# Attention and expert block on one core: who splits the value tiles into two 16-bit parts

## The chip, the cores and the metric

One core of one Trainium2 chip runs the whole block. The metric is the device time of one execution in microseconds (us); three executions of the kernel before took 1038.29, 1038.40 and 1039.34 us, so its median is 1038.4 us. The inputs are two sequences of 1024 tokens with 256 features each, 16 heads of 128, and 8 experts of rank 128.

## The reference

What matters of it, shortened:

```
h  = layernorm(x) * (1 + ca) + sa
q, k, v = h W_Q[h] + b_Q, h W_K[h] + b_K, h W_V[h] + b_V        # per head
attn    = softmax(causal(q k^T / sqrt(128)))
x  = x + ga * (sum over heads of (attn v) W_O[h] + b_O)
h  = layernorm(x) * (1 + cb) + sb
x  = x + gb * sum over experts of combine[:, e] * (h Wa[e] Wb[e])     # top 2 of 8
```

The products are kept near float32 accuracy: an operand is split into a coarse part (`hi`) and the rest (`lo`), and one product is three matmuls, hi*hi, hi*lo and lo*hi (lines 790 to 792). For attention times values the parts are 16-bit floats.

## The kernel before

The program has three blocks: `prepare` (first normalisation, first weights), `attend` and `experts`. The change is in `attend`.

`attend` runs over 8 pairs of heads. The first and the last pair are written out; the six between them are one loop (`Fori`) on each engine. A pair has four **units** u = 0 to 3 (batch = u // 2, head of the pair = u % 2), and a unit has eight **steps** q = 0 to 7, one for each tile of 128 queries. This text writes (u, q) for a step. A tile (u, q) of queries passes these stations:

- PE makes the scores of the tile two steps ahead (`score`, line 797). It waits until the exponential of the tile two before has emptied that half of `s_tile`.
- DVE adds the causal mask and takes the row maximum (`maximum`, lines 1068 to 1075), ACT the exponential (`exponential`, line 963), DVE the reciprocal of the row sum (`invert`, line 1081).
- POOL writes the coarse 16-bit half of the probabilities (`half_hi`, line 682) and a scaled reciprocal (line 684). DVE writes the fine half (`half_lo`, line 1120), the only DVE instruction of the steady loop with two large inputs in SBUF.
- SP issues two transposing DMAs for the tile (line 646), one for each half, into `pT`.
- PE multiplies `pT` with the values (`attend_values`, line 850) when the tiles 0 to 3 (first half of the queries, c = 0, at step 5) or 4 to 7 (c = 1, at step 4 of the next unit) have landed.

Between these, each step carries "pieces" from the tables `PIECES_EVEN` and `PIECES_ODD` (line 38): projections of queries and keys for the next unit (`proj`), attention output (`z`), output projection (`wo`, even units) and **values** (`v`, odd units, at steps 0, 1, 6 and 7). A values piece makes two tiles of 128 tokens by 256 columns in one PSUM bank, 512 columns in all. `bank_free` (line 577) keeps PE from writing the bank again until the semaphore in `LEFT` (line 574) says that it has been emptied. There are 4 values pieces for each batch in each pair, 64 in all; unit 1 makes those of batch 1, unit 3 those of batch 0 of the next pair.

A values piece is emptied in two steps: ACT writes the coarse 16-bit part (`hi_values`, line 975, instruction at 977), then DVE reads the bank again and writes the rest (`lo_values`, line 1102, instruction at 1105). DVE runs it between `invert` and `half_lo` of the same step.

POOL also splits the raw weights (`split_weights`, lines 704 and 706: those of the output at (1, 0), of the values at (2, 0), of queries and keys at (3, 0)) and adds the output projections to `acc` (`add_projected`, line 692). In the last pair POOL and DVE already lead over to the experts (`towards_experts`): residual sums, statistics, the first guess of the reciprocal root, centering, at the steps in the tables of line 616. The residual needs `x_first`, a part of x loaded again.

## Time and profile before

| what | value |
|---|---|
| median of 3 runs | 1038.4 us |
| profiled execution, its own time | 1038.75 us |
| its span | 1036.3 us |
| PE busy | 938.3 us (91%) |
| PE weight loads busy | 742.0 us (72%) |
| DVE busy | 822.2 us (79%) |
| ACT busy | 484.5 us (47%) |
| POOL busy | 533.2 us (51%) |

The profile is one execution. Its own time stands 2.4 us above its span and 0.35 us above the median. Busy shares are averages over `prepare` (until about 25 us), `attend` (until about 915 us) and `experts`. Which engine sets the pace of a stretch is seen from the idle time of PE in it and from what ended that idle time. Taken from one start of `half_hi` on tile (u, 0) to the next, units 0 to 3 of the loop take 27.7 to 29.6, 24.7, 26.6 and 26.6 us; a late pair, 517.0 to 622.9 us, takes 105.9 us.

### The profile page before, as it was taken

The page shows a single profiled execution, that of the slowest core. Times are in us where ns is not written, and L with a number is a line of the kernel's source. Part 1 is how long each engine was busy: PE and PEld are TensorE (multiplying, and loading weights), DVE is VectorE, ACT ScalarE, POOL GpSimd, SP SyncE. Part 2 cuts the span into 40 slices and gives each one's busy share as a digit, 9 for nine tenths or more (in the row PEclk, how much of TensorE's full clock was granted, in tenths as well). Part 3 has the DMA queues.
Part 4 walks back from the last instruction along what each step waited for, and adds up shares of the span by engine and source line. Part 5 has one row for each costly group of instructions (what it writes and reads, how often), then busy time and mean ns, then how long its engine had stood idle before and what let it go on. Part 6 is the DMA issues. An engine that isn't in the chain of part 4 may idle for free. (4 is left out here: it accounts for less than half of the span.)

```text
span 1036.3 us, 20025 instructions
## 1 busy us (share of the span) xinstructions
PE 938.3 (91%) x5441; PEld 742.0 (72%) x5441; DVE 822.2 (79%) x2178; ACT 484.5 (47%) x953; POOL 533.2 (51%) x723
## 2 busy tenths in 40 slices
PE   6889998999999999998999899989998996888997
PEld 5777776776777777776777677767776775667886
DVE  7698887887788778887888688878878889768676
ACT  2465554544454445454554455545544444333432
POOL 2156645564555455554646455645564557345534
PEclk9899999999999999999999999999999998799999
DMA  5255455546444445445444544454447553520001
GB/s 173 58 90 94 89 131 93 92 92 125 96 91 92 89 113 100 87 86 123 97 86 91 126 95 92 85 125 91 92 91 137 124 93 72 90 71 1 22 21 41
DMA packets 322100, 94.79 MB, mean 91 GB/s; under 512 B 312432, under 2 KB 318704, under 8 KB 321904
## 3 DMA queue, kind: packets, MB, share of 16 engines
q1 hardware_dynamic: 322032, 94.08, 43.9%
q8 instruction: 19, 0.31, 0.1%
q14 instruction: 49, 0.40, 0.1%
HBM read 16.42 MB, written 2.10 MB: 18 GB/s over the span
## 5 line engine op out<-in xcount | busy, mean ns | idle before, releaser
L682 POOL TENSOR_SCALAR halves<-probs,inv_sum 128x128 f16<-128x128 f32 (+7 forms) x256 | 216.1, 844 | 401.9 <-issue 237.6
L963 ACT ACTIVATE probs<-s_tile,neg_max 128x128 f32<-128x128 f32 (+7 forms) x256 | 189.3, 739 | 218.3 <-DVE neg_max L1075 217.6
L1120 DVE SCALAR_TENSOR_TENSOR halves<-probs,inv_scaled,halves 128x128 f16<-128x128 f32 (+7 forms) x256 | 245.1, 958 | 8.9 <-POOL inv_scaled L684 8.6
L790 PE MATMUL s_tile<-k_hi,q_hi 128*128 128x512 f32 (+3 forms) x384 | 140.4, 366 | 24.7 <-ACT probs L963 24.2
L1071 DVE TENSOR_REDUCE m_rest<-s_tile 128x1 f32<-128x128 f32 (+6 forms) x224 | 153.1, 683 | 0.0
L790 PE MATMUL z_bank<-pT,v_hi 128*128 128x512 f16 (+3 forms) x384 | 127.1, 331 | 12.2 <-DMA pT<-halves 6.2
L791 PE MATMUL s_tile<-k_lo,q_hi 128*128 128x512 f32 (+3 forms) x384 | 134.6, 351 | 0.0
L792 PE MATMUL s_tile<-k_hi,q_lo 128*128 128x512 f32 (+3 forms) x384 | 133.9, 349 | 0.0
L1068 DVE CUSTOM_DVE_ANT_0 s_tile<-s_tile,mask 128x128 f32<-128x128 f32 x256 | 74.5, 291 | 68.1 <-PE s_tile L792 57.8
L791 PE MATMUL z_bank<-pT,v_hi 128*128 128x512 f16 (+3 forms) x384 | 126.7, 330 | 0.0
L790 PE MATMUL p_bank<-h_hi,w_qkv_hi 128*128 128x512 f32 x256 | 106.3, 415 | 20.1 <-POOL w_qkv_lo L706 10.2
L792 PE MATMUL z_bank<-pT,v_lo 128*128 128x512 f16 (+3 forms) x384 | 123.5, 330 | 0.0
L790 PEld LDWEIGHTS s_tile<-k_hi,q_hi 128*128 128x128 f32 x384 | 73.9, 193 | 44.8 <-ACT probs L963 35.9
L791 PE MATMUL p_bank<-h_lo,w_qkv_hi 128*128 128x512 f32 x256 | 102.1, 399 | 0.0
L792 PE MATMUL p_bank<-h_hi,w_qkv_lo 128*128 128x512 f32 x256 | 101.7, 397 | 0.0
L692 POOL TENSOR_TENSOR acc<-acc,projected 128x512 f32<-128x512 f32 x60 | 93.2, 1553 | 0.0
L684 POOL TENSOR_SCALAR inv_scaled<-inv_sum 128x1 f32<-128x1 f32 x256 | 91.4, 357 | 0.0
L790 PE MATMUL p_bank<-w_o_hi,z_hi 128*128 128x256 f32 x256 | 76.8, 300 | 7.8 <-DVE z_lo L1128 7.6
L791 PEld LDWEIGHTS s_tile<-k_lo,q_hi 128*128 128x128 f32 x384 | 74.2, 193 | 8.5
L792 PEld LDWEIGHTS s_tile<-k_hi,q_lo 128*128 128x128 f32 x384 | 73.7, 192 | 8.3
L972 ACT ACTIVATE q_hi<-p_bank,biases 128x512 fp32r<-128x512 f32 x64 | 44.1, 689 | 75.4 <-issue 56.6
L790 PE MATMUL p_bank<-w_qkv_hi,h_hi 128*128 128x256 f32 x256 | 74.6, 292 | 3.5 <-DVE q_lo L1099 3.0
(227 smaller groups left out, 2161.1 us busy)
## 6 DMA issues: line engine op xcount, KB each, us to landing
pT<-halves SPq DMA_TRANSPOSE x512, 2.6
raw<-in_wqkv SPq DMA_DIRECT2D x7, 768.0 KB, 4.9
raw<-in_wo SPq DMA_DIRECT2D x8, 256.0 KB, 2.8
out<-acc SPq DMA_DIRECT2D x3, 512.0 KB, 3.0
acc<-in_x SPq DMA_DIRECT2D x2, 512.0 KB, 5.1
wm<-in_wmod SPq DMA_DIRECT2D x1, 1024.0 KB, 9.1
acc<-in_x SPq DMA_DIRECT2D x1, 1024.0 KB, 11.4
x_first<-in_x SPq DMA_DIRECT2D x1, 1024.0 KB, 6.8
```

What stands on the lines that cost most here:

```text
L682: pool.tensor_scalar(halves[s][:, 0, 0:q + 1, :], probs[s][:, 0:(q + 1) * P].rearrange("p (k n) -> p k n", n=P), inv_sum[:, s:s + 1], P_SC ...
L684: pool.tensor_scalar(inv_scaled[:, s:s + 1], inv_sum[:, s:s + 1], P_SCALE, None, ALU.mult).then_inc(S["inv_scaled"], 1)
L692: pool.tensor_tensor(dst, dst, projected[k % 2][:, :], ALU.add).then_inc(S["wo_added"], 1)
L790: mm(dst, a[0], b[0], start=start, stop=False)
L791: mm(dst, a[0], b[1], start=False, stop=False)
L792: return mm(dst, a[1], b[0], start=False, stop=stop)
L963: nc.scalar.activation(probs[s][:, 0:w], s_tiles[q % 2][:, 0:w], ACT.Exp, bias=neg_max[:, s:s + 1], scale=SCALE, accum_out=row_sum[:, s:s ...
L972: nc.scalar.activation(dst[0][:, :], bank[:, :], ACT.Identity, bias=bias_of(kind, i, u % 2)).then_inc(S["proj_hi"], 1)
L1068: v.tensor_tensor_reduce(out=diag, in0=diag, in1=mask[:, :], scale=1.0, scalar=-3e38, op0=ALU.add, op1=ALU.max, accum_out=m_diag[:, s:s + ...
L1071: v.tensor_reduce(out=m_rest[:, s:s + 1], in_=t[:, 0:q * P], axis=AX.X, op=ALU.max).then_inc(S["partial_max"], 1)
L1120: v.scalar_tensor_tensor(out=halves[s][:, 1, 0:q + 1, :], in0=probs[s][:, 0:(q + 1) * P].rearrange("p (k n) -> p k n", n=P), scalar=inv_sc ...
```

## The change

ACT now empties a values piece in one pass: it writes the scaled values as float32 into `v_out`, one of two buffers that lie in the first four rows of `x_first` (`take_values`). That frees the bank: `LEFT["v"]` is `v_out` instead of `v_lo`. DVE's instruction is gone. POOL reads the buffer twice (`halve_values`): a cast gives the coarse 16-bit part, a subtraction the rest. It does so one step later: for the pieces of steps 0, 1 and 6 at steps 1, 2 and 7 of the same unit, for that of step 7 at step 0 of the next unit, each time behind the `half_hi` of that step.

Since `x_first` is now in use until the last values are split, its load in the last pair moves from the head of the pair to behind step (2, 1), and waits for the last `v_lo`. The tables of the residual, the statistics, the guess and the centering move by up to two steps.

```diff
+        v_out = [x_first[:, 2 * n:2 * n + 2, :].rearrange("p t n -> p (t n)") for n in range(2)]
...
-        LEFT = {"proj": S["proj_lo"], "v": S["v_lo"], "wo": S["wo_out"],
+        LEFT = {"proj": S["proj_lo"], "v": S["v_out"], "wo": S["wo_out"],
...
-        RESIDUAL_AT = [(2, 3), (2, 4), (2, 7), (3, 1)]
-        STATS_AT = [(2, 5), (2, 6), (3, 1), (3, 2)]
-        GUESS_AT = [(2, 7), (3, 3)]
-        CENTER_AT = [(3, 0), (3, 4)]
+        RESIDUAL_AT = [(2, 5), (2, 6), (2, 7), (3, 1)]
+        STATS_AT = [(2, 6), (2, 7), (3, 1), (3, 2)]
+        GUESS_AT = [(3, 0), (3, 3)]
+        CENTER_AT = [(3, 1), (3, 4)]
...
+                            if last and (u, q) == (2, 1):
+                                sp.wait_ge(S["v_lo"], v_to(PAIRS - 1, 1, 3))
+                                sp.dma_start(x_first, g["x"].rearrange("b (t p) d -> p (b t) d", p=P)[:, 0:QT, :]).then_inc(S["x_first_in"], 16)
...
-                sp.dma_start(x_first, g["x"].rearrange("b (t p) d -> p (b t) d", p=P)[:, 0:QT, :]).then_inc(S["x_first_in"], 16)
...
+                def halve_values(i, b, k):
+
+                    hi, lo = [x[:, 2 * k:2 * k + 2, :].rearrange("p t n -> p (t n)") for x in vals[b]]
+                    wait_apart(pool, pool_spare, (S["v_out"], v_to(i, b, k)), (S["z_psum"], z_to(i - 1, 2 * b + 1, 1)))
+                    pool.tensor_copy(hi, v_out[k % 2]).then_inc(S["v_hi"], 1)
+                    wait(pool, S["v_hi"], v_to(i, b, k))
+                    pool.tensor_tensor(lo, v_out[k % 2], hi, ALU.subtract).then_inc(S["v_lo"], 1)
...
+                        for k, at in enumerate(V_AT):
+                            for n, b in ((1, 1), (3, 0)):
+                                if not (last and n == 3) and (u, q) == (n, at + 1):
+                                    halve_values(i + (n == 3), b, k)
+                                if (u, q) == (2, at - QT + 1) and n == 1:
+                                    halve_values(i, 1, k)
+                                if not first and (u, q) == (0, at - QT + 1) and n == 3:
+                                    halve_values(i, 0, k)
...
-                def hi_values(bank, i, b, k):
-                    wait_apart(act, act_spare, (S["v_psum"], v_to(i, b, k)), (S["z_psum"], z_to(i - 1, 2 * b + 1, 1)))
-                    nc.scalar.activation(vals[b][0][:, 2 * k:2 * k + 2, :].rearrange("p t n -> p (t n)"), bank[:, :],
-                                         ACT.Copy, scale=v_scale[:, bass.ds(i, 1)]).then_inc(S["v_hi"], 1)
+                def take_values(bank, i, b, k):
+                    wait_apart(act, act_spare, (S["v_psum"], v_to(i, b, k)), (S["v_lo"], v_to(i, b, k) - 2))
+                    nc.scalar.activation(v_out[k % 2], bank[:, :], ACT.Copy, scale=v_scale[:, bass.ds(i, 1)]).then_inc(S["v_out"], 1)
...
-                def lo_values(bank, i, b, k):
-                    hi, lo = [x[:, 2 * k:2 * k + 2, :].rearrange("p t n -> p (t n)") for x in vals[b]]
-                    wait(dve, S["v_hi"], v_to(i, b, k))
-                    v.scalar_tensor_tensor(out=lo, in0=bank[:, :], scalar=v_scale[:, bass.ds(i, 1)], in1=hi,
-                                           op0=ALU.mult, op1=ALU.subtract).then_inc(S["v_lo"], 1)
```

Before the first pair the four pieces of batch 0 are handled in the same way, and PE waits there for `v_out` where it waited for `v_lo`.

**POOL, loop body, steps (1, 0) to (1, 4).** The tile of width 128(q+1) in `halves` is the one for step q. Before:

```order
L706 TENSOR_TENSOR w_o_lo<-raw,w_o_hi 128x512 [waits w_hi]
L92 ISA
L682 TENSOR_SCALAR halves<-probs,inv_sum 128x256 [waits landed1,inv_ready,mask_ready]
L684 TENSOR_SCALAR inv_scaled<-inv_sum 128x1
L692 TENSOR_TENSOR acc<-acc,projected 128x512 [waits wo_out,acc_set]
L92 ISA
L682 TENSOR_SCALAR halves<-probs,inv_sum 128x384 [waits landed2,inv_ready,mask_ready]
L684 TENSOR_SCALAR inv_scaled<-inv_sum 128x1
L92 ISA
L682 TENSOR_SCALAR halves<-probs,inv_sum 128x512 [waits landed3,inv_ready,mask_ready]
L684 TENSOR_SCALAR inv_scaled<-inv_sum 128x1
```

With the change, from the tile of width 384 on:

```order
L685 TENSOR_SCALAR halves<-probs,inv_sum 128x384 [waits landed2,inv_ready,mask_ready]
L687 TENSOR_SCALAR inv_scaled<-inv_sum 128x1
L92 ISA
L701 CAST v_hi<-x_first 128x512 [waits z_psum,v_out,mask_ready]
L703 TENSOR_TENSOR v_lo<-x_first,v_hi 128x512 [waits v_hi]
L92 ISA
L685 TENSOR_SCALAR halves<-probs,inv_sum 128x512 [waits landed3,inv_ready,mask_ready]
L687 TENSOR_SCALAR inv_scaled<-inv_sum 128x1
L92 ISA
L701 CAST v_hi<-x_first 128x512 [waits z_psum,v_out,mask_ready]
L703 TENSOR_TENSOR v_lo<-x_first,v_hi 128x512 [waits v_hi]
L92 ISA
```

A cast and a subtraction now stand ahead of the coarse halves of tiles 3 and 4. Unit 3 has the same rows behind the splits of the query and key weights.

**DVE, end of the loop body, step (3, 7), and its jump back.** Before:

```order
L1081 RECIPROCAL inv_sum<-row_sum 128x1 [waits exp_done]
L1099 SCALAR_TENSOR_TENSOR q_lo<-p_bank,biases,q_hi 128x512 [waits proj_hi]
L1105 SCALAR_TENSOR_TENSOR v_lo<-p_bank,v_scale,v_hi 128x512 [waits v_hi]
L1120 SCALAR_TENSOR_TENSOR halves<-probs,inv_scaled,halves 128x1024 [waits inv_scaled,half_hi]
L1247 UNCONDITIONAL_BRANCH
```

With the change:

```order
L1104 RECIPROCAL inv_sum<-row_sum 128x1 [waits exp_done]
L1122 SCALAR_TENSOR_TENSOR q_lo<-p_bank,biases,q_hi 128x512 [waits proj_hi]
L1137 SCALAR_TENSOR_TENSOR halves<-probs,inv_scaled,halves 128x1024 [waits inv_scaled,half_hi]
L1260 UNCONDITIONAL_BRANCH
```

Nothing stands between the fine part of the queries and `half_lo` any more.

**SP, last pair, steps (2, 1) to (2, 2).** With the change:

```order
L647 DMA_TRANSPOSE pT<-halves 128x2x128 [waits half_hi]
L647 DMA_TRANSPOSE pT<-halves 128x2x128 [waits half_lo]
L660 DMA x_first<-in_x 128x8x256 [waits v_lo]
L647 DMA_TRANSPOSE pT<-halves 128x3x128 [waits half_hi]
L647 DMA_TRANSPOSE pT<-halves 128x3x128 [waits half_lo]
```

The load stood ahead of all transposes of that pair; now those of tiles 2 and 3 of unit 2 are issued behind it.

## Rows read from the trace of the kernel before

**Rows 1.** The page's first section: busy us, share of the span, instructions, by engine.

```profile
PE 938.3 (91%) x5441; PEld 742.0 (72%) x5441; DVE 822.2 (79%) x2178; ACT 484.5 (47%) x953; POOL 533.2 (51%) x723
```

**Rows 2.** One pair: length; busy us of PE, PEld, DVE, ACT, POOL; clock, DMA.

```profile
517.00:622.90 105.90, 98.77 (x581) 76.70 (x580) 85.66 (x227) 52.51 (x105) 56.80 (x81) 1.00 0.49 99
```

**Rows 3.** Waits of PE in that pair: total us, times, longest us.

```profile
PE s_tile L790 <- ACT probs L963: 3.1, 2, 2.4
PE p_bank L790 <- POOL w_qkv_lo L706: 1.4, 1, 1.4
PE p_bank L790 <- DVE v_lo L1105: 1.0, 2, 0.5
```

**Rows 4.** DVE's subtraction: busy us, mean ns, idle before it; durations min/median/max.

```profile
L1105 DVE SCALAR_TENSOR_TENSOR v_lo<-p_bank,v_scale,v_hi 128x512 f16<-128x512 f32 x64 | 47.6, 744 | 20.6 <-ACT v_hi L977 20.5
...
L1105 DVE SCALAR_TENSOR_TENSOR v_lo<-p_bank,v_scale,v_hi x64: 729/750/753, 33.7 to 838.3; 128x512 f16<-128x512 f32 x64
```

**Rows 5.** POOL groups by shape, same columns.

```profile
L692 POOL TENSOR_TENSOR acc<-acc,projected 128x512 f32<-128x512 f32 x60 | 93.2, 1553 | 0.0
...
L706 POOL TENSOR_TENSOR w_qkv_lo<-raw,w_qkv_hi 128x512 fp32r<-128x512 f32 x21 | 27.0, 1285 | 1.7
...
L704 POOL CAST w_qkv_hi<-raw 128x512 fp32r<-128x512 f32 x21 | 13.3, 632 | 0.4
```

**Rows 6.** DVE in order of time (start us, us), end of a loop body.

```profile
571.36 0.75 DVE L1105 SCALAR_TENSOR_TENSOR v_lo<-p_bank,v_scale,v_hi 128x512 f16<-128x512 f32 x1 [0.65 <-ACT v_hi L977]
572.02 1.28 DVE L1120 SCALAR_TENSOR_TENSOR halves<-probs,inv_scaled,halves 128x1024 f16<-128x1024 f32 x1
575.39 0.30 DVE L1068 CUSTOM_DVE_ANT_0 s_tile<-s_tile,mask 128x128 f32<-128x128 f32 x1 [2.09 <-issue]
```

**Rows 7.** PE at the same place.

```profile
577.11 0.50 PE L790 MATMUL s_tile<-k_hi,q_hi 128*128 128x512 f32 x1 [2.44 <-ACT probs L963]
```

**Rows 8.** One form of `half_lo` on DVE, with POOL idle and with POOL busy.

```profile
576.35 0.35 DVE L1120 SCALAR_TENSOR_TENSOR halves<-probs,inv_scaled,halves 128x128 f16<-128x128 f32 x1
...
602.18 0.98 DVE L1120 SCALAR_TENSOR_TENSOR halves<-probs,inv_scaled,halves 128x128 f16<-128x128 f32 x1
```

**Rows 9.** POOL in order of time, unit 1.

```profile
601.72 1.30 POOL L706 TENSOR_TENSOR w_o_lo<-raw,w_o_hi 128x512 fp32r<-128x512 f32 x1
...
604.93 0.76 POOL L682 TENSOR_SCALAR halves<-probs,inv_sum 128x384 f16<-128x384 f32 x1
...
606.52 0.69 POOL L682 TENSOR_SCALAR halves<-probs,inv_sum 128x512 f16<-128x512 f32 x1 [0.65 <-issue]
```

**Rows 10.** DVE in order of time, unit 1: `half_lo` of tiles 2 and 3.

```profile
606.96 0.66 DVE L1120 SCALAR_TENSOR_TENSOR halves<-probs,inv_scaled,halves 128x384 f16<-128x384 f32 x1
...
609.49 0.89 DVE L1120 SCALAR_TENSOR_TENSOR halves<-probs,inv_scaled,halves 128x512 f16<-128x512 f32 x1
```

**Rows 11.** PE in order of time: first product of `attend_values`, units 1 and 2.

```profile
614.37 0.39 PE L790 MATMUL z_bank<-pT,v_hi 128*128 128x512 f16 x1
...
640.54 0.38 PE L790 MATMUL z_bank<-pT,v_hi 128*128 128x512 f16 x1 [0.18 <-issue]
```

**Rows 12.** The same product in unit 3 of the second pair, held by its transposes.

```profile
214.48 0.38 PE L790 MATMUL z_bank<-pT,v_hi 128*128 128x512 f16 x1 [0.41 <-DMA pT<-halves]
```

**Rows 13.** DVE: `half_lo` of tile 3 ahead of the products in Rows 12 and, in unit 2, Rows 11.

```profile
210.29 0.93 DVE L1120 SCALAR_TENSOR_TENSOR halves<-probs,inv_scaled,halves 128x512 f16<-128x512 f32 x1
...
636.59 0.93 DVE L1120 SCALAR_TENSOR_TENSOR halves<-probs,inv_scaled,halves 128x512 f16<-128x512 f32 x1
```

**Rows 14.** The page's DMA issues: KB each, median us from issue to landing.

```profile
pT<-halves SPq DMA_TRANSPOSE x512, 2.6
...
x_first<-in_x SPq DMA_DIRECT2D x1, 1024.0 KB, 6.8
```

**Rows 15.** POOL, last pair: the first guess of the reciprocal root.

```profile
866.84 1.09 POOL L761 TENSOR_TENSOR rstd<-var,power 128x4 f32<-128x4 f32 x1
```

**Rows 16.** PE, last pair: first transpose for the experts.

```profile
873.48 1.09 PE L887 MATMUL p_bank<-ident,xn_first 128*128 128x128 f32 x4 [4.92 <-DVE xn_first L1169]
```

More of the change, by code:

```diff
@@ L518, in attend @@
                  "half_hi", "half_lo", "wv_squares", "norm_psum", "v_bound", "bound_chain", "z_psum", "z_hi", "z_lo",
-                 "proj_psum", "proj_hi", "proj_lo", "v_psum", "v_hi", "v_lo", "wo_psum", "wo_out", "wo_added", "wo_last")
+                 "proj_psum", "proj_hi", "proj_lo", "v_psum", "v_out", "v_hi", "v_lo", "wo_psum", "wo_out", "wo_added", "wo_last")
         S = {n: sem(n) for n in names}
@@ L692, in add_projected @@
                     pool.tensor_tensor(dst, dst, projected[k % 2][:, :], ALU.add).then_inc(S["wo_added"], 1)
+                def halve_values(i, b, k):
[4 more added lines that the diff above has]
+                    pool.tensor_tensor(lo, v_out[k % 2], hi, ALU.subtract).then_inc(S["v_lo"], 1)
+                V_AT = [at for at, what, _ in PIECES_ODD if what == "v"]
                 WO_AT = [at for at, what, _ in PIECES_EVEN if what == "wo"]
@@ L775, in _ @@
                                    base=0, pattern=[[-1, P]], channel_multiplier=1).then_inc(S["mask_ready"], 1)
+                for k in range(2):
+                    halve_values(0, 0, k)
                 half_hi(0, 0, 0)
+                for k in range(2, 4):
+                    halve_values(0, 0, k)
                 pair(0, True, False)
@@ L937, in _ @@
                 for k in range(2, 4):
-                    pe.wait_ge(S["v_lo"], k - 1)
+                    pe.wait_ge(S["v_out"], k - 1)
                     first_projection(k)
@@ L1014, in hi_h2 @@
                                          scale=mod[:, 2, c, 0:1], bias=mod[:, 3, c, 0:1]).then_inc(S["h2_full"], 1)
-                TAKE = {"proj": hi_projection, "v": hi_values, "z": hi_z, "h1": hi_h1, "h2": hi_h2, "wo": take_projected}
+                TAKE = {"proj": hi_projection, "v": take_values, "z": hi_z, "h1": hi_h1, "h2": hi_h2, "wo": take_projected}
                 def pair(i, first, last):
@@ L1042, in _ @@
                 for k in range(2):
-                    hi_values(p_bank[k % 2], 0, 0, k)
+                    take_values(p_bank[k % 2], 0, 0, k)
                 exponential(0, 0, 0)
@@ L1047, in _ @@
                 for k in range(2, 4):
-                    hi_values(p_bank[k % 2], 0, 0, k)
+                    take_values(p_bank[k % 2], 0, 0, k)
                 pair(0, True, False)
@@ L1210, in _ @@
                 TAKE = {"router": lambda bank, i, b, n: take_routed(logits_in(bank), n), "proj": lo_projection,
-                        "v": lo_values, "wo": add_projected, "z": lo_z, "h1": lo_h1, "h2": lo_h2}
+                        "wo": add_projected, "z": lo_z, "h1": lo_h1, "h2": lo_h2}
                 def pair(i, first, last):
@@ L1221, in pair @@
                         for n, what, k in pieces:
-                            if what != "wo" or last and u == UNITS - 1:
+                            if what in TAKE and (what != "wo" or last and u == UNITS - 1):
                                 TAKE[what](bank_of(n, k), *target(i, u, what, k), k)
@@ L1235, in _ @@
                     lo_h1(None, 0, 0, EARLY + k)
-                for k in range(2):
-                    lo_values(p_bank[k % 2], 0, 0, k)
                 dve.wait_ge(S["mask_ready"], 1)
@@ L1243, in _ @@
                     lo_projection(p_bank[k % 2], 0, 0, k)
-                for k in range(2, 4):
-                    lo_values(p_bank[k % 2], 0, 0, k)
                 pair(0, True, False)
```

## The prediction

> **What bounds the kernel now.** I read the page's busy shares first [rows 1], then the windows of one pair [rows 2], then who ends PE's idle time [rows 3]. PE is busy 91% of the span, in a steady pair 98.8 of 105.9 us, at the full clock. So PE sets the pace, and no change of another engine can win more than the 7.1 us for which PE idles in a pair. In that pair those gaps are few and repeat: one of 2.4 and one of 0.7 us for an exponential [rows 3, 7], 1.4 us for POOL's weight split, two of about 0.5 us for `v_lo`, and some for fine parts of z and q. DVE is close behind, 85.7 of 105.9 us. POOL has 56.8, so 49 us free. The question is therefore not whether POOL has room for the work but whether it has room at the places to which it goes.
>
> **What is removed.** 64 subtractions of 744 ns on DVE, 47.6 us [rows 4], 6.0 us a pair. DVE also waited 20.5 us for ACT's coarse part ahead of them. ACT's 64 instructions stay, one for one, from the same bank and with as many elements, and write float32; I cost that at nothing, since ACT is under half busy. PE gets its bank back after ACT, not after DVE.
>
> **What is added.** 64 casts and 64 subtractions on POOL. The nearest rows are the weight splits, equal in width: 632 and 1285 ns [rows 5]. The subtraction has one 16-bit input and output, which no row shows; its bounds are 1285 ns and the 1553 ns of the 512-wide sum. I take 1.9 us for a piece (at most 2.2 us), 123 us in all. POOL goes from 533 to about 656 us, 63% of the span.
>
> **The price that the busy times don't show** is a lock between DVE and POOL. `half_lo` of a 128-wide tile takes 0.35 us with POOL idle, but 0.98 us when it starts inside POOL's 1.30 us split [rows 8, 9]: it ends 0.14 us after the split does. It was blocked to the end of it, not slowed in proportion. The removed `v_lo` reads one input from PSUM and one from SBUF; its 64 durations lie between 729 and 753 ns, whatever POOL did [rows 4]. So the change removes work that never met the lock and adds 128 instructions that take it. The Trainium skill (SBUF — State Buffer, Who interferes with whom) states this as an exclusive lock, held for a whole instruction, between GpSimd and a VectorE instruction with two SBUF inputs. By that rule the waits below stand; without it they would be nothing and the sum would come out as the first rival. The trace agrees with the rule, by the 0.98 us.
>
> **Walk through one pair**, each place in time units of the rows (all later times shift with what is gained before):
>
> 1. *Loop edge, (3, 7) to (0, 0).* DVE waits 0.65 us for ACT's `v_hi`, subtracts, writes `half_lo`, jumps back, and 2.09 us pass before its next instruction [rows 6]. PE has nothing to do for 2.44 us there [rows 7]. Without `v_lo`, `half_lo` starts at about 570.7 and not 572.0: 1.3 us earlier, all of it in PE's gap. In unit 0 the piece of step 7 is split on POOL behind `half_hi` of tile 1, and I find each `half_lo` then delayed by 0.1 to 0.5 us of lock, mostly where DVE waited for PE or ACT. I keep 1.2 us. The loop has five such edges: **-6.0 us**. The two boundaries outside the loop have no jump back and no such gap: I put -0.2 us.
> 2. *Unit 1.* POOL is through with tile 2 at 605.9 [rows 9]. The first split runs to 607.85. `half_lo` of tile 2 wants to start at 606.96 [rows 10] and ends at 608.25, not 607.6. POOL's tile 3 follows, then the second split, 609.15 to 611.1. `half_lo` of tile 3 ends at 611.65, not 610.38: 1.3 us late. PE needs its transpose at 614.37 [rows 11]. How much slack is there? Where PE waits for just that transpose, it starts 3.3 us after `half_lo` ended (210.29 + 0.93 to 214.48) [rows 12, 13]; the DMA itself takes 2.6 us [rows 14]. Here 3.99 us were left, so 0.7 us of slack, and PE loses about 0.5 us. In eight pairs: **+4.0 us**. DVE catches up behind it, where it waits for scores.
> 3. *Unit 1 to 2.* The bank wait of 0.54 us goes. POOL splits the piece of step 6, then the value weights, then `half_hi` of tile 1, which is ready 1.1 us later than before. DVE, whose `half_lo` of (1, 7) is 1.4 us earlier, gives nearly all of that back waiting for it. The exponential that held PE for 0.7 us comes in time. But the next product of probabilities and values in unit 2 already starts as soon as its transpose lands, 3.02 us after `half_lo` (637.52 to 640.54) [rows 11, 13], and that `half_lo` comes only 0.3 us earlier. So of 1.25 us on offer 0.3 us stay: eight times, **-2.4 us**.
> 4. *Unit 3.* Here POOL first splits the query and key weights for 4 us; PE's 1.4 us wait on them stays [rows 3]. Then the same rows as in unit 1 follow, and I take the same 0.5 us. Seven times: **+3.5 us**. The 0.5 us for the bank at step 6 falls into item 1's gap and is not counted twice.
>
> Sum over the pairs: -6.2 + 4.0 - 2.4 + 3.5 = -1.1 us.
>
> **Ends.** At the head, DVE's four subtractions stand before the first maxima; two of them delay scores, and POOL is idle there: -0.7 us. In the last pair, the centering goes from step (3, 0) to (3, 1). PE already waits 4.92 us for it at its first transpose for the experts [rows 16]. The guess, done at 866.84 now [rows 15], comes behind a residual, a `half_hi` and a sum, at about 871.5; the transposes start near 876.4, 2.9 us later, of which DVE, by doing the maxima first, gives back about 1: **+2.0 us**. The load of `x_first`, 1 MB and 6.8 us [rows 14], leaves the head of the last pair, where it runs ahead of the transposes of unit 0, and comes in front of two transposes of unit 2. What it costs there it costs now in unit 0: I put the two against each other, within 2 us either way.
>
> Total: -1.1 - 0.7 + 2.0 = +0.2 us against the profiled execution's 1038.75, or **1038.6 us** against the median of 1038.4. A measurement of this kernel can tell about 0.2% from no change, 2.1 us. My forecast is thus that gains and locks cancel; its own range, with +-0.3 us for each of some fifteen places, is 1033 to 1044.
>
> **Rivals.**
>
> *The lock does not reach PE.* If POOL's splits fall where DVE waits, or the transposes have more slack than I read, items 2 and 4 cost nothing and item 3 gives its 1.25 us: five edges 6.6, eight times 1.25 = 10, head 0.7, tail +2: -15.3, so 1023 us. For it: DVE loses 8.6 us of work and waiting in each pair (6.0 + 2.6) [rows 4], and PE's `v_lo` waits are plain in the trace. Against it: the slack of 0.7 us or none [rows 11 to 13].
>
> *The transposes of tile 3 are late in full* (slower). The place is `half_lo` of (1, 3) and (3, 3), the price 1.25 us each if the slack is gone, as it is in unit 2 now: 15 x 1.25 = 18.8 instead of 7.5, and with nothing left of item 3 another 2.4: 1038.6 + 13.7 = 1052 us. It decides once a split takes 0.4 us more than 1.9, or once a transpose needs 3.7 us. For it: the upper bound of POOL's price. POOL needs 1.9 us for what DVE does in 0.74 [rows 4, 5]. The Trainium skill (GPSIMD Engine Reference, Engine selection) advises VectorE for elementwise work on two inputs and would thus lean to this rival.
>
> *POOL's own jump back becomes the bound.* POOL now works to 573.9 before its jump. At DVE's 2.1 us it is back at 576.0, 1.0 us behind the reciprocal that it needs; DVE then loses some of item 1. If its jump costs 3.5 us, item 1 is gone and the time is 1044 us.
>
> *The change does little*, because POOL and DVE shift together and each gap closes on another: within 2 us of before, for other reasons than the sum.
>
> **How the numbers follow.** Forecast (cancel) 0.40, of which 0.20 within 2.1 us, 0.10 on either side; lock hidden 0.27; transposes late in full 0.18; POOL's jump 0.09; little happens 0.06. Faster by over 0.2%: 0.10 + 0.27 = 0.37, plus 0.02 of the jump case = 0.39. Within: 0.20 + 0.06 = 0.26. Slower: 0.10 + 0.18 + 0.07 = 0.35. The range reaches to the first two rivals, with 1 in 10 left out on each side: 1022 to 1052 us.
>
> **What would show it.** In the profile after: no DVE wait on `v_hi`; 64 POOL casts of 0.6 and 64 subtractions of 1.3 us; DVE busy near 822 - 48 + the lock; the mean of `half_lo` at 256, 384 and 512 wide up by 0.2 to 0.6 us. PE's 2.44 us gap at the loop edge should be about 1.2, the 0.5 and 0.7 us gaps gone, and new waits of 0.5 us "on DMA pT" stand ahead of the products of c = 0 in units 1 and 3. PE's wait at the first expert transpose should be 5 to 8 us. If the units after are shorter than 28.0, 24.7, 26.6, 26.6 us by 0.5 us or more in units 1 and 2, the lock was hidden; if unit 1 or 3 is longer by over 1 us, the second rival holds.

## The result, and the profile after

The changed kernel takes **1034.12 us** (median of 15 runs, 1030.14 to 1036.92), the kernel before beside it 1040.61 us (15 runs, 1037.57 to 1048.83). The ratio is 0.9927 with a 95% interval of 0.9905 to 0.9948: 7.6 us faster, between 5.4 and 9.9. The profiled execution of the changed kernel took 1034.97 us, with a span of 1033.2. The forecast was no change, 1038.6 us, in a range of 1022 to 1052. The time lies inside that range, but the kernel became faster, clear of the noise, and the sum had said that it would not.

The busy shares first, as in [rows 1].

```profile
PE 936.6 (91%) x5441; PEld 739.0 (72%) x5441; DVE 809.6 (78%) x2114; ACT 481.6 (47%) x953; POOL 658.8 (64%) x851
```

POOL does 125.6 us more, near the 123 forecast. DVE does only 12.6 us less, though 47.6 us of subtraction left it [rows 4]: 35 us came back, because the profile counts an instruction that stands behind POOL as busy: `half_lo` is up by 19.4 us in all (245.1 to 264.5), two small instructions of the values' scale by 10 (below); the rest is spread.

Next the windows of one pair, cut at the start of each unit (columns as in [rows 2]: PE, PEld, DVE, ACT, POOL busy, clock, DMA).

```profile
565.60:670.00 104.40, 98.79 (x580) 76.27 (x579) 83.68 (x219) 52.14 (x106) 72.69 (x97) 1.00 0.50 101
565.60:592.10 26.50, 24.82 (x145) 19.10 (x145) 19.14 (x54) 12.96 (x27) 16.39 (x22) 1.00 0.59 130
592.10:616.70 24.60, 24.38 (x145) 18.88 (x145) 20.91 (x54) 12.86 (x27) 18.31 (x24) 1.00 0.49 96
616.70:643.50 26.80, 24.80 (x148) 19.27 (x147) 22.74 (x60) 13.41 (x28) 17.88 (x24) 1.00 0.45 88
643.50:670.00 26.50, 24.80 (x147) 19.02 (x145) 20.90 (x54) 12.91 (x27) 20.10 (x27) 1.00 0.46 89
```

The units were 28.0, 24.7, 26.6 and 26.5 us before. All of the gain of a steady pair, 105.9 to 104.4 us, is in unit 0. At the loop edge DVE's `half_lo` of (3, 7) starts 0.4 us into unit 0, 1.8 before, and DVE's next instruction behind the jump back now waits 2.0 us for scores from PE, where before the profile showed 2.09 us of "issue" and no wait [rows 6]. DVE no longer holds PE up there by its jump. Who ended PE's waits there (against [rows 3]):

```profile
PE z_bank L814 <- DMA pT<-halves: 1.7, 1, 1.7
PE p_bank L814 <- POOL w_qkv_lo L718: 1.4, 1, 1.4
PE p_bank L814 <- DVE q_lo L1122: 1.1, 4, 0.3
PE s_tile L814 <- ACT probs L987: 0.9, 1, 0.9
```

The exponentials fell from 3.1 to 0.9 us, and the two waits for `v_lo` are gone. In their place stands one wait of 1.7 us for a transpose, and it is in unit 2, not in units 1 and 3 where the forecast had put two of 0.5 us. Last, POOL's new groups:

```profile
L703 POOL TENSOR_TENSOR v_lo<-x_first,v_hi 128x512 f16<-128x512 f32 x64 | 78.1, 1220 | 5.5
L701 POOL CAST v_hi<-x_first 128x512 f16<-128x512 f32 x64 | 51.4, 804 | 8.0 <-ACT x_first L1001 8.0
```

The subtraction is a little cheaper than I took it (1220 ns for 1285), the cast dearer (804 for 632). The cast takes 0.61 us undisturbed, but 1.66 us where it starts 0.08 us behind DVE's 1.28 us `half_lo` of a 1024-wide tile: the lock works in both directions.

The whole span, from the starts of the pairs (POOL's first `half_hi` in each), in us:

| | start of pair 0 | pair 0 | 1 | 2 | 3 | 4 | 5 | 6 | start of the last pair to the end |
|---|---|---|---|---|---|---|---|---|---|
| before | 37.1 | 107.1 | 105.7 | 107.0 | 107.5 | 105.8 | 105.8 | 105.8 | 254.4 |
| after | 37.6 | 106.9 | 107.9 | 104.4 | 104.4 | 104.4 | 104.4 | 104.3 | 258.9 |

Three facts need an explanation: 1.5 us less in each of pairs 2 to 6; in pairs 1 to 3 another 1 to 2 us, of either sign; and 4.5 us more at the end. My theory before the experiments: the gain is the loop edge alone, one of four pieces brings it, the other three bring nothing, unit 2 is held by the lock, and the later tables cost the end. The rival for each is said in its expectation.

### The profile page after: what moved, and what is told of

Its sections match the earlier page's. It is cut to its first block and busy times, and to the rows that moved or that the text cites. A ratio compares the mean times of both kernels' runs of the same rounds, so it can differ in the third digit from the quotient of the medians.

```text
span 1033.2 us, 20161 instructions
## 1 busy us (share of the span) xinstructions
PE 936.6 (91%) x5441; PEld 739.0 (72%) x5441; DVE 809.6 (78%) x2114; ACT 481.6 (47%) x953; POOL 658.8 (64%) x851
## 5 line engine op out<-in xcount | busy, mean ns | idle before, releaser
L685 POOL TENSOR_SCALAR halves<-probs,inv_sum 128x128 f16<-128x128 f32 (+7 forms) x256 | 222.8, 870 | 256.2 <-issue 171.4
L1137 DVE SCALAR_TENSOR_TENSOR halves<-probs,inv_scaled,halves 128x128 f16<-128x128 f32 (+7 forms) x256 | 264.5, 1033 | 45.3 <-POOL inv_scaled L687 45.0
L814 PE MATMUL s_tile<-k_hi,q_hi 128*128 128x512 f32 (+3 forms) x384 | 139.5, 363 | 13.7 <-ACT probs L987 13.2
L814 PE MATMUL p_bank<-h_hi,w_qkv_hi 128*128 128x512 f32 x256 | 104.2, 407 | 15.0 <-POOL w_qkv_lo L718 10.0
L814 PEld LDWEIGHTS z_bank<-pT,v_hi 128*128 128x128 f16 x384 | 37.8, 98 | 67.5 <-issue 40.4
L687 POOL TENSOR_SCALAR inv_scaled<-inv_sum 128x1 f32<-128x1 f32 x256 | 84.9, 332 | 0.0
L703 POOL TENSOR_TENSOR v_lo<-x_first,v_hi 128x512 f16<-128x512 f32 x64 | 78.1, 1220 | 5.5
```

What stands on the lines that cost most here:

```text
L685: pool.tensor_scalar(halves[s][:, 0, 0:q + 1, :], probs[s][:, 0:(q + 1) * P].rearrange("p (k n) -> p k n", n=P), inv_sum[:, s:s + 1], P_SC ...
L687: pool.tensor_scalar(inv_scaled[:, s:s + 1], inv_sum[:, s:s + 1], P_SCALE, None, ALU.mult).then_inc(S["inv_scaled"], 1)
L703: pool.tensor_tensor(lo, v_out[k % 2], hi, ALU.subtract).then_inc(S["v_lo"], 1)
L814: mm(dst, a[0], b[0], start=start, stop=False)
L1137: v.scalar_tensor_tensor(out=halves[s][:, 1, 0:q + 1, :], in0=probs[s][:, 0:(q + 1) * P].rearrange("p (k n) -> p k n", n=P), scalar=inv_sc ...
```

## Experiments

Twelve kernels, three groups of four, each group on one chip with its own runs of the kernel before. Ratios are to these, with 95% intervals.

### Which piece brings the gain: only_3 and only_012

In both, `ON_POOL` names the pieces that ACT copies to SBUF as float32 and POOL splits; the others are split out of PSUM by ACT and DVE as before, with semaphores of their own.

```diff
+        ON_POOL = [3]          # only_3;  [0, 1, 2] in only_012
...
                 def halve_values(i, b, k):
+                    if k not in ON_POOL:
+                        return
...
                 def take_values(bank, i, b, k):
+                    if k not in ON_POOL:
+                        nc.scalar.activation(vals[b][0][:, 2 * k:2 * k + 2, :]..., bank[:, :], ACT.Copy, ...)
+                        return
...
+                def lo_values(bank, i, b, k):
+                    if k in ON_POOL:
+                        return
```

> Only the piece of step 7 (the one at the loop edge and at the end of unit 1) goes through ScalarE's float32 copy and GpSimd's split; the other three pieces of a sequence are split by VectorE out of PSUM as before. The tables at the end are the changed kernel's. Theory A (the gain of the changed kernel is the loop edge: VectorE free 1.3 us earlier before its jump back): steady pairs 104.4 to 104.9 us, as in the changed kernel, and a time within 2 us of it, 1032 to 1036. Rival B (the gain is spread over all pieces, a quarter each): steady pairs 105.4 to 105.6, and with the dearer end 1040 to 1043 us.

> The complement: the pieces of steps 4, 5 and 6 go through ScalarE's copy and GpSimd, that of step 7 is split by VectorE as before. Theory A: PE's 2.4 us gap at the loop edge stays, steady pairs 105.4 to 105.9 us, time 1040 to 1044 us with the dearer end. Rival B (three quarters of the gain): pairs 104.8, time 1035 to 1037.

**only_3**: 1026.8 us, ratio 0.9874 (0.9851 to 0.9897), 13.1 us faster than before. **only_012**: 1040.47 us, ratio 1.0007 (0.9989 to 1.0024), no difference. Piece 3 brings the gain and the other three do not, as theory A has it, and rival B is out; but one piece alone brings more than four, which neither foresaw. (Pieces 0 to 2 stand at steps 0, 1 and 6; the "4, 5 and 6" of the expectation is a slip.) And one sentence of theory A failed in only_012: PE's 2.4 us at the loop edge did not stay. It fell to 1.2 to 1.6 us. DVE no longer waits for ACT before `v_lo` there, so that `half_lo` starts 0.5 us earlier; it takes 2.15 us beside POOL's subtraction, but DVE's next instruction follows its end by 0.5 to 0.9 us and not by 2.1. Why the jump costs less there is open. A new wait of 1.1 to 1.7 us for a transpose, later in unit 0, took most of the gain back. So only_012 shows that the three pieces bring no net gain, not that they leave the edge alone. The pair of only_3, then the changed kernel's units beside it:

```profile
557.71:661.01 103.30, 98.66 (x580) 76.65 (x579) 84.72 (x225) 52.50 (x105) 61.48 (x84) 1.00 0.51 102
```

| steady pair, us | unit 0 | 1 | 2 | 3 | pair |
|---|---|---|---|---|---|
| before | 28.0 | 24.7 | 26.6 | 26.5 | 105.8 |
| after | 26.5 | 24.6 | 26.8 | 26.5 | 104.4 |
| only_3 | 26.6 | 24.7 | 25.6 | 26.5 | 103.3 |
| only_012 | 27.6 to 27.9 | 24.6 | 26.6 | 26.5 | 105.3 to 105.5 |

So with piece 3 alone unit 2 too is shorter, by 1.0 us, which the changed kernel loses again. (In the last pair of only_3's loop unit 2 takes 26.1 us; why is seen further down.)

### The end: before_new_tail

```diff
-        RESIDUAL_AT = [(2, 3), (2, 4), (2, 7), (3, 1)]
+        RESIDUAL_AT = [(2, 5), (2, 6), (2, 7), (3, 1)]
...
-        CENTER_AT = [(3, 0), (3, 4)]
+        CENTER_AT = [(3, 1), (3, 4)]
...
+                            if last and (u, q) == (2, 1):
+                                sp.wait_ge(S["v_lo"], v_to(PAIRS - 1, 1, 3))
+                                sp.dma_start(x_first, ...)
```

> The kernel before with two things of the change alone: the load of x_first late in the last pair, and the later steps of residual, statistics, guess and centering. The values are split by VectorE as before. Theory A (these tables and the late load make the end dearer): slower than before by 3 to 5 us, all of it behind the start of the last pair. Rival B (the dearer end of the changed kernel comes from GpSimd's pieces or the lock): within 1.5 us of before.

1043.86 us, ratio 1.0032 (1.0007 to 1.0058): 3.3 us slower, between 0.7 and 6.0, as theory A has it. PE's first transpose for the experts waits 6.67 us here, against 4.92 in [rows 16], and 6.65 in the changed kernel, whose row is:

```profile
868.86 1.09 PE L911 MATMUL p_bank<-ident,xn_first 128*128 128x128 f32 x4 [6.65 <-DVE xn_first L1186]
```

In the changed kernel it stands 94.5 us behind the start of the last pair, 91.6 before: 2.9 us later. The profiled execution of before_new_tail shows almost none of the loss (254.9 us behind the last pair's start against 254.4); but at 1038.14 us it is the fastest of its twelve runs, so here the timed runs decide. The last part of one execution scatters by several us, as a later run shows.

### Unit 2: w_late and acc_late

```diff
# w_late
-                        if (u, q) == (2, 0) and not last:
+                        if (u, q) == (2, 4) and not last:
                             split_weights(raw_qkv[:, 2, :], w_of(2), wsplit_to(i, 1))
# acc_late
-                            if (u, q) in ((2, at + 1), (3, at - QT + 1)):
+                            if (u, q) in ((2, at + (3 if at < 2 else 1)), (3, at - QT + 1)):
                                 add_projected(i, 0, k)
```

> The changed kernel with GpSimd's split of the value weights at step (2, 4) instead of (2, 0), so that it no longer stands ahead of half_hi and inv_scaled at the start of unit 2. Theory A (the 1.7 us for which PE waits for a transpose in unit 2 comes from VectorE standing behind GpSimd there): that wait falls to 0.5 us or less, pairs 103.2 to 103.6, time 1025 to 1029 us. Rival B (the weights are then late, or the lock moves to another half_lo): pairs 104 to 105, within 3 us of the changed kernel, with a new wait for w_qkv_lo or pT.

**w_late**: 1029.24 us, ratio 0.9903 (0.9878 to 0.9927), unit 2 26.1 us, pair 103.6. The wait for the transpose fell from 1.70 to 0.96 us, not to 0.5: between the two theories. What was left had another cause. In DVE's order of time in unit 2 of the changed kernel stand two tiny instructions, of 128x1 and 128x2 elements:

```profile
625.75 0.90 DVE L256 SCALAR_TENSOR_TENSOR size_of<-size_of,h_bound 128x1 f32<-128x1 f32 x1
...
627.44 1.29 DVE L263 TENSOR_SCALAR biases<-biases,v_scale  x1 [0.18 <-DVE v_scale L261]
628.77 0.62 DVE L1137 SCALAR_TENSOR_TENSOR halves<-probs,inv_scaled,halves 128x384 f16<-128x384 f32 x1
...
631.22 0.93 DVE L1137 SCALAR_TENSOR_TENSOR halves<-probs,inv_scaled,halves 128x512 f16<-128x512 f32 x1
```

and in POOL's, at the same times, two sums into `acc`:

```profile
625.35 1.28 POOL L695 TENSOR_TENSOR acc<-acc,projected 128x512 f32<-128x512 f32 x1
...
627.44 1.26 POOL L695 TENSOR_TENSOR acc<-acc,projected 128x512 f32<-128x512 f32 x1
```

`size_of` ends 0.02 us after the first sum, `biases` 0.03 us after the second. Before, they took 0.33 and 0.23 us. In the steady pairs of w_late they take 1.3 and 0.23 us, 0.7 us less together than in the changed kernel, which is about what the wait lost: moving the split of the weights moved the sums behind it. These instructions make the values' scale (`bound_values`), and `half_lo` of tiles 2 and 3, whose transposes PE then waits for, stand behind them in DVE's order.

> The changed kernel with two of GpSimd's sums into acc moved from steps (2, 1) and (2, 2) to (2, 3) and (2, 4), so that they no longer stand beside VectorE's small instructions that make the values' scale. Theory A (PE's 1.7 us wait for a transpose in unit 2 comes from these small instructions, which stood behind the sums: 0.90 us for one and 1.29 us for another that took 0.33 and 0.23 before): they take 0.2 to 0.4 us again, the wait falls to 0.8 us or less, pairs 103.4 to 103.8. Rival B (the wait comes from VectorE's late start in unit 2, behind the split of the value piece and the weights): the wait stays within 0.3 us of 1.7 and pairs within 0.3 us of 104.4.

**acc_late**: 1027.71 us, ratio 0.9866 (0.9833 to 0.9899), pair 103.1. The same instructions, and PE's product:

```profile
618.90 0.30 DVE L256 SCALAR_TENSOR_TENSOR size_of<-size_of,h_bound 128x1 f32<-128x1 f32 x1
...
619.99 0.23 DVE L263 TENSOR_SCALAR biases<-biases,v_scale  x1 [0.18 <-DVE v_scale L261]
...
622.70 0.93 DVE L1137 SCALAR_TENSOR_TENSOR halves<-probs,inv_scaled,halves 128x512 f16<-128x512 f32 x1
...
626.46 0.38 PE L814 MATMUL z_bank<-pT,v_hi 128*128 128x512 f16 x1 [0.19 <-issue]
```

Theory A holds: the wait is gone but for 0.2 us, and unit 2 takes 25.5 us instead of 26.8. Rival B is out for this wait: POOL's split of a value piece and of the weights at the start of unit 2 is where it was.

### The loop edge by itself: edge_only and unit1_only

Both put one piece of eight on POOL, out of the two that only_3 puts there.

```diff
+        def on_pool(b, k):
+            return (b, k) == (0, 3)          # edge_only;  (1, 3) in unit1_only
```

> One piece in eight goes through ScalarE's copy and GpSimd: the fourth of the even sequence, which stands at the loop edge, (3, 7) to (0, 0). All others are split by VectorE as before; the tables at the end are the changed kernel's. Theory A (two separate gains: 1.4 us in unit 0 from the loop edge, 1.0 us in unit 2 from the same piece at the end of unit 1): unit 0 at 26.6 us and unit 2 at 26.6 us as before, pairs 104.3 to 104.6, time 1033 to 1037 us. Rival B (the two are one: a shorter backlog of VectorE at one place carries to the other): units 0 and 2 both shorter, pairs 103.3 to 103.8, time 1026 to 1029 us.

> One piece in eight on GpSimd: the fourth of the odd sequence, which stands at the end of unit 1. All others are split by VectorE as before; later tables at the end. Theory A (a gain of its own in unit 2, since GpSimd's and VectorE's order at its start lets half_lo of tile 3 come 0.9 us earlier): unit 0 28.0 us as before, unit 2 25.6 to 26.1 us (26.1 if VectorE's scale instruction loses the lock to a sum, as in one run before this), pairs 104.8 to 105.5, time 1037 to 1042 us. Rival B (no gain without the piece at the loop edge): pairs 105.7 to 106.

**edge_only**: 1035.04 us, ratio 0.9939 (0.9913 to 0.9966), unit 0 26.5, unit 2 26.5, pair 104.3: theory A, two gains that are separate. This single piece gives 6.3 us (3.5 to 9.1) with the dearer end in it, nearly the whole result of the change.

**unit1_only**: 1043.95 us, ratio 1.0026 (1.0004 to 1.0047), slower, while I had put 1037 to 1042. Unit 2 did shrink to 25.6 us in every pair. But unit 0 took 27.5, 29.6, 31.0, 29.7 and 29.6 us in pairs 2 to 6. The windows of unit 0 in pair 4 and of unit 1 behind it:

```profile
462.62:492.60 29.98, 26.96 (x144) 21.04 (x142) 19.28 (x54) 12.41 (x27) 10.68 (x16) 0.89 0.49 110
492.60:517.26 24.66, 23.89 (x141) 18.37 (x141) 21.57 (x57) 13.01 (x26) 14.89 (x21) 1.00 0.49 96
```

The granted clock is 0.89 there: part of the unit ran at the lower level, 1.2 GHz, and PE was busy 27 us with work that takes it 25. PE had just stood idle for 2.44 us at the loop edge. (This profiled execution, 1049.33 us, is the slowest of the twelve; but the mean granted clock of all twelve is 0.965, against 0.974 in the 23 runs of the kernel before on the same chip, so the dips are not of this execution alone.) The kernel before shows the same twice, in pairs 2 and 3; here its unit 0 of pair 3, and of pair 5 without it:

```profile
356.97:386.52 29.55, 26.53 (x149) 20.79 (x148) 19.80 (x55) 13.02 (x27) 11.68 (x18) 0.94 0.51 116
570.21:598.20 27.99, 24.98 (x149) 19.59 (x148) 20.18 (x55) 13.06 (x27) 11.67 (x18) 1.00 0.55 123
```

I counted unit 0 of pairs 2 to 6 in all 14 profiles. In the four kernels with the long gap, 2.0 to 2.5 us (before, before_new_tail, before_acc_late, unit1_only), 8 of 20 ran with a dip, each 1.1 to 3 us. In the nine kernels where the gap is 1.0 us or less, none of 45; in only_012, where PE idles for at most 1.7 us, none of 5. Pair 1 is left out of this count, since its unit 0 has another idle time of PE in every kernel. It shows the same: of the twelve kernels where that idle time is 2.0 to 3.3 us ten dip behind it, of the two with 1.4 and 1.7 us neither. The changed kernel dips there (0.94, unit 0 29.4 us; 27.7 before, without a dip), which is its 2.1 us in the table. So closing the gap seems to gain more than its own length. That is an association over many units and not a controlled trial, and why unit1_only dips more often than the others is open.

### More work on POOL: twice

```diff
                     wait(pool, S["v_hi"], v_to(i, b, k))
+                    pool.tensor_tensor(lo, v_out[k % 2], hi, ALU.subtract).then_inc(S["v_once"], 1)
+                    wait(pool, S["v_once"], v_to(i, b, k))
                     pool.tensor_tensor(lo, v_out[k % 2], hi, ALU.subtract).then_inc(S["v_lo"], 1)
```

> The changed kernel with each of GpSimd's 64 subtractions done twice, 1.2 us more in each piece. Theory A (half_lo of tile 3 stands behind GpSimd's piece in units 1 and 3, and the transposes have only the slack that is left of 3.1 us after it): half_lo of tile 3 ends 1.0 to 1.3 us later still, PE waits 0.8 to 1.3 us for a transpose in each of units 1 and 3 and more in unit 2, pairs 107 to 109 us, time 1055 to 1070 us. Rival B (the lock only takes idle time of VectorE): pairs within 0.6 us of 104.4, time below 1040 us.

1049.22 us, ratio 1.0077 (1.0045 to 1.011), below theory A and above B. The pair is 105.9 us; units 1 and 3 grew by 0.4 us each, unit 2 by 0.8, and PE has no wait for a transpose in units 1 and 3. Why: `half_lo` of tile 3 in unit 1 ends 12.8 us into the unit, 0.1 us *earlier* than in the changed kernel. DVE in unit 1, then POOL:

```profile
613.35 1.00 DVE L1139 SCALAR_TENSOR_TENSOR halves<-probs,inv_scaled,halves 128x512 f16<-128x512 f32 x1
```

```profile
613.19 0.61 POOL L701 CAST v_hi<-x_first 128x512 f16<-128x512 f32 x1
613.89 1.47 POOL L703 TENSOR_TENSOR v_lo<-x_first,v_hi 128x512 f16<-128x512 f32 x1
```

POOL, later now, comes to its subtraction when DVE is already at work, and it is POOL that waits (1.47 us for 1.17). Adding work to a piece did not make `half_lo` wait longer; it moved who came first. The run says nothing about what 1.2 us of lateness would cost in units 1 and 3. Nor does it show what makes units 1 and 3 longer; that is open. In the two profiles the 16 us against the changed kernel are 3.8 in the head (pair 0 starts at 41.5 us), 8.5 in the pairs and 3.7 at the end.

### Putting the end back, and a control: only_3_old_tail, before_acc_late, only_3_old_acc, all_old_acc

The copies need only 2 KB of a partition each, so `x_first` can be loaded in two parts, and the tables of before can stay:

```diff
-        v_out = [x_first[:, 2 * n:2 * n + 2, :]...]
+        v_out = [x_first[:, 6:8, :]...]          # only_3_old_...;  2 * n + 4:2 * n + 6 in all_old_acc
+                sp.dma_start(x_first[:, 0:6, :], ...)       # where before loads it
...
+                                sp.dma_start(x_first[:, 6:QT, :], ...)      # (2, 1) of the last pair; all_old_acc cuts at 4 instead of 6
...
-                    pool.wait_ge(S["x_first_in"], 16)
+                    pool.wait_ge(S["x_first_in"], 16 if 2 * k < 6 else 32)
```

The two with "acc" also have acc_late's line, and before_acc_late has that line alone.

> Only the piece of step 7 on GpSimd, its float32 copy in the last quarter of x_first; x_first is loaded in two parts, three quarters where the kernel before loads it, the last quarter late in the last pair; the tables of residual, statistics, guess and centering are the kernel's before. Theory A (the later tables cost 2 to 3 us at the end): pairs 103.3 us as with the later tables, PE's wait at the first transpose for the experts back to about 5 us, time 1023 to 1025 us. Rival B (the end is not dearer by the tables): 1026 to 1028 us.

1023.71 us, ratio 0.9833 (0.9802 to 0.9864). PE's wait for the experts' transpose is 4.01 us, and the time is where theory A had it. But the pair is 103.7, not 103.3, and unit 2 26.1 us. DVE in unit 2, in only_3 and then in this kernel:

```profile
617.85 0.22 DVE L256 SCALAR_TENSOR_TENSOR size_of<-size_of,h_bound 128x1 f32<-128x1 f32 x1
```

```profile
619.23 1.40 DVE L256 SCALAR_TENSOR_TENSOR size_of<-size_of,h_bound 128x1 f32<-128x1 f32 x1
```

Both start 8.90 us into their unit, and POOL's sum starts in both within 0.01 us of 9.01. In one DVE gets through first, in the other it waits for the whole sum. It happens within one kernel too: in the last pair of only_3's loop, the one with 26.1 us in unit 2, `size_of` takes 1.42 us. These runs don't show what decides between two instructions 0.1 us apart; the two have to be kept apart.

> The kernel before with only the two sums into acc moved from steps (2, 1) and (2, 2) to (2, 3) and (2, 4). Theory A (the collision of sums and scale instructions is made by the change, which shifts GpSimd's work; before, the scale instructions pass beside the sums in 0.33 and 0.23 us): unit 2 stays within 0.3 us of 26.6, pairs within 0.3 of 105.8, time within 3 us of before. Rival B (the sums cost the kernel before as much): pairs 104.5 to 105, time 1029 to 1033 us.

1040.63 us, ratio 1.0001 (0.9976 to 1.0027), unit 2 26.5 to 26.6 us: moving the sums does nothing to the kernel before. Theory A. The profiled execution is also a warning: with the same tables and the same load as before it takes 258.2 us from the start of the last pair to the end, where [rows 1]'s execution takes 254.4. So the 4.5 us by which the changed kernel's end is longer in one profile can't be read as a cost.

> The piece of step 7 alone on GpSimd, the two-part load of x_first with the tables of before, and the two sums moved to (2, 3) and (2, 4). Theory A (gains of separate places add up): unit 2 at 25.6 us or less, pairs 103.1 to 103.3, end as in the kernel before to within 3 us, time 1018 to 1022 us. Rival B (the next late thing in unit 2 takes it back): pairs 103.7, time 1023 to 1026.

> All four pieces on GpSimd as in the changed kernel, with the sums moved as before and the tables and three quarters, here one half, of the load of x_first as in the kernel before. Theory A (tables and late load cost 2 to 3 us at the end of the changed kernel, the other pieces cost nothing once the sums are out of the way): pairs 103.1, time 1023 to 1026 us, within 3 us of the run with one piece. Rival B (four pieces cost the end 2 us or more by themselves): 1026 to 1029 us.

**only_3_old_acc**: 1022.09 us, ratio 0.9809 (0.9776 to 0.9841), pair 103.3. **all_old_acc**: 1021.24 us, ratio 0.9809 (0.9775 to 0.9843), pair 103.1. One piece or four on POOL give the same within the noise, once the sums stand elsewhere and the end is as before. Both beat the kernel before by 20 us (16 to 23), and the changed kernel, by the quotient of the ratios, by 12. Both pairs are where theory A had them. The time of all_old_acc is 2 us below theory A's band, that of only_3_old_acc on the upper edge of its band. only_3_old_acc's profiled execution takes 258.3 us from the start of the last pair, 3.9 more than before where 3 were allowed, but it is the slowest of its six; all_old_acc's takes 253.6. The pair of all_old_acc:

```profile
559.79:662.90 103.11, 98.78 (x580) 76.36 (x579) 82.12 (x219) 52.20 (x106) 72.76 (x97) 1.00 0.50 102
```

## Why the prediction was wrong

By its own steps.

**What bounds the kernel**: right. PE's busy time in a pair is 98.8 us before and after, and every microsecond gained is idle time of PE's. **Price of a piece on POOL**: right, 2.0 us for 1.9.

**Item 1, the loop edge (-6.0 us)**: right in mechanism, small in size. PE's gap went from 2.44 to 0.94 us, unit 0 from 28.0 to 26.5, so 1.5 us and not 1.2, five times 7.5 us. The lock that was charged against it fell on POOL: `half_lo` started 0.08 us ahead of POOL's cast, and the cast waited. Not seen at all was what stands behind it: the granted clock. Two of the five units 0 of the profiled execution before ran at 0.94 and took 1.2 and 1.6 us longer. The rows were there to be read, since pairs 2 and 3 are 107.0 and 107.5 us long. I worked from one pair at full clock and took its 105.9 us for all. By the profiles with the gap, leaving out unit1_only, 4 of 15 units dip: some 2 us per execution, an estimate. The mean granted clock of whole executions does not show it in the changed kernel (0.974 in 15 runs, 0.973 to 0.975 in the kernel before on the three chips); with the end put back it is 0.976 and 0.977 in all_old_acc and only_3_old_tail, and 0.975 in only_3_old_acc.

**Items 2 and 4, `half_lo` of tile 3 in units 1 and 3 (+4.0 and +3.5 us)**: this is the step that failed and turned the sign. The lock is there: DVE's instruction is late by 0.8 us in both (it ends 13.0 us into unit 1, 12.1 before). PE loses nothing. only_012 has the same lateness (13.0 us into unit 1) and no wait there either. I had two numbers too high. The lateness was put at 1.3 us for a measured 0.8. And the time from the end of `half_lo` to a product that waits for it was put at 3.3 us, from the one row of the second pair that showed a wait [rows 12, 13] (it is in unit 2, not in unit 3); where PE waits in the steady pairs of the later runs it is 2.8 to 2.9 us. The slack was thus 1.1 us and not 0.7, more than the lateness.

What was overlooked is the queue that issues the transposes. SP issues them one after another, in unit 1 before 1.35 to 1.41 us apart, since it has a backlog there. The transpose of the fine half of tile 3 in [rows 12]'s unit, in unit 1 before, and in unit 1 with the change:

```profile
211.73 1.19 SPq L646 DMA_TRANSPOSE pT<-halves  x1
```

```profile
611.45 1.19 SPq L646 DMA_TRANSPOSE pT<-halves  x1
```

```profile
605.20 1.19 SPq L647 DMA_TRANSPOSE pT<-halves  x1
```

`half_lo` had ended at 211.22, 610.38 and 605.08 us. So 0.5 us of the 3.3 was time in SP's queue. In unit 1 the transpose stood there for 1.07 us before and for 0.12 us with the change, and was issued at the same place of the unit, 13.2 and 13.1 us into it: the lateness of 0.8 us went into time in which the transpose had waited its turn anyway. In unit 3 the queue held it for 0.44 us before, and PE came to the product 1.04 us behind the landing, where 0.35 us is what passes when PE waits. A sum of 7.5 us out of fifteen places rested on the difference of the two numbers, 0.5 us a place. The first rival ("the lock does not reach PE") said precisely this, as more slack in the transposes than I had read, and had the second highest chance, 0.27. Without the 7.5 us the prediction's own sum is -7.3 us, close to the measured -7.6; that closeness is luck in part, since item 3 gave nothing and the end cost more than was put, while the edge and the clock gave more.

**Item 3, unit 1 to 2 (-2.4 us)**: wrong in size and incomplete in mechanism. The two waits on offer, 0.54 and 0.7 us, did go. But `half_lo` of (2, 3) came 0.8 us later than before, not 0.3 earlier; unit 2 took 26.8 us for 26.6, unit 1 24.6 for 24.7. Net, nothing. I had followed the lock through the wide instructions and missed two of 128x1 and 128x2 elements, which cost 0.6 and 1.1 us behind POOL's sums. POOL's two sums stand 1.8 us later in the unit than before and DVE's two small instructions 0.3 to 0.8 us earlier, so that they meet, and every DVE instruction with the lock's form had to be looked at again, not only the long ones. acc_late shows it.

**Head (-0.7 us)**: pair 0 starts 0.5 us later in the profile. No run isolates it.

**End (+2.0 us)**: right in sign and place, and within the interval. The transposes for the experts come 2.9 us later, the figure of the text before it gave back 1 us; DVE gives back none. The timed price of tables and load together is 3.3 us (0.7 to 6.0); no run separates the two. only_3_old_tail against only_3, and all_old_acc against acc_late, give 4 and 6 us by their ratios, within the same interval.

Summed with measured terms: -7.5 (edges) -2 (clock, estimate) +1.2 (unit 2, seven times 0.17) -0.3 (unit 1, seven times 0.05) +3.3 (end) = -5.3 us, against the measured -7.6 (5.4 to 9.9). The difference of 2 us is inside the intervals.

**The rivals.** "The lock does not reach PE", 1023 us: right for units 1 and 3; for unit 2 only once the sums are moved. With that and the end put back, all_old_acc takes 1021 us. "Transposes late in full", 1052 us: no wait for a transpose appeared in units 1 and 3. "POOL's own jump back": in the changed kernel POOL ends its last piece before the jump at 569.00 us, and at 570.38 its next `half_hi` has waited for DVE's reciprocal, which ends at 570.22. So POOL is back in time, and DVE waits at the edge for PE, not for POOL.

The exclusive lock itself, on which half of the text rested, is borne out by every run with pieces on POOL. The Trainium skill (SBUF — State Buffer, Who interferes with whom) adds that issue order and not shape decides who blocks. The trace agrees at the loop edge (0.08 us apart) and in twice (0.54 us apart), where POOL started second and waited; in only_3 and only_3_old_tail the starts in the profile stand in the same order, 0.11 us apart, and the outcome differs, so there it does not settle the matter. I had cited that section and used only its first half: I let POOL always win.

## What to carry to other kernels

A difference of half a microsecond between a lateness and a slack, read from one row and multiplied by fifteen, is no term of a sum: take the same figure from every place where the wait occurs, look whether the transfer was issued at once or stood in its queue, and if the sign hangs on it, forecast two cases. When work moves between VectorE and GpSimd, list every instruction of VectorE that can meet the lock near the new times, the tiny ones in a serial chain first, and move GpSimd's free work (here two sums) away from them. And look whether a gap of TensorE's is followed by a dip of its clock: closing it may give more than its length.

## What the runs showed of the hardware

- A VectorE instruction of 128x2 elements waits for a whole GpSimd instruction: `biases` took 1.29 us in each of six pairs of the changed kernel and 0.23 in acc_late. It is a `tensor_scalar` on one SBUF tensor. The 224 `neg_max`, `tensor_scalar` too but 128x1, averaged 214 ns before and after, none above 250. `size_of`, a 128x1 instruction with two inputs in SBUF, waited as well, 0.90 to 1.42 us for 0.22 to 0.33. The Trainium skill (SBUF — State Buffer, Who interferes with whom) says that `tensor_scalar` can enter a two-port mode, when its operands meet some conditions, and can then contend; the trace agrees for two elements and shows no contention for one.
- The lock costs GpSimd as well: its cast of 128x512 took 1.66 us for 0.61 behind VectorE's 1.28 us instruction.
- Two instructions that start 0.1 us apart took the lock in either order in two kernels with otherwise equal schedules there, and in different pairs of only_3: 0.22 or 1.40 us for the same `size_of`.
- The transposing DMAs of tiles 2 and 3 in unit 1, all from one queue with a backlog, were issued 1.35 to 1.41 us apart and landed 2.3 to 2.4 us later. One stood in the queue for 1.07 us behind the instruction that it waited for.
- In units 0 of pairs 2 to 6 behind an idle of TensorE of 2.0 to 2.5 us the granted clock was below 1.00 in 8 of 20 cases, with idles of at most 1.7 us in none of 50.
